# Expert results laid out for 4 KB runs a partition, blocks of one image half, and stores by image halves

### What is the reference?

```python
x = x + conv_attention(layernorm_over_channels(x))     # (4, 128, 64, 64)
t = to_tokens(x)                                       # (4, 4096, 128)
n = layernorm(t)
probs = softmax(n @ gate_w + gate_b)                   # 16 experts
top_probs, top_idx = top_k(probs, 2)                   # then scaled to the sum 1
expert_out = einsum(silu(n @ w1[e]) * (n @ w2[e]), w3[e])
t = t + sum over the two chosen experts of top_probs * expert_out
x = from_tokens(t)                                     # (4, 128, 64, 64)
```

### Which lines change?

A row of `expert_out` is numbered by image, half of the image, group n of four positions, token p of 128, position q of the group, and choice k, in this order. So partition p of a block finds its eight rows (q, k) in one run of 4 KB, where it found four runs of 1 KB, and a block holds one half (top or bottom 32 rows of pixels) of four positions instead of two whole positions. Four blocks fill half an image, which is stored by itself (1 MB) from one of four half-image buffers in the same space. The finish of a block is four additions of 128 x 128 instead of two of 128 x 256. VectorE's additions run one block ahead through a pair of images, and SyncE's loop over pairs of images is unrolled.

```diff
--- before.py
+++ after.py
@@ -202,7 +202,7 @@
 
         zr, t0 = region(big0, 4, 4, TOP * C)
         zs, t0 = region(t0, 2, 4, C)
-        img, t0 = region(t0, 2, TOK)
+        img, t0 = region(t0, 4, TOK // 2)
 
         block = ctx.enter_context(nc.Block())
 
@@ -502,33 +502,31 @@
 
             for u in range(XRING):
                 sp.wait_ge(sm(f"y_stored{u}"), ROUNDS * 32)
-            z_view = expert_out.rearrange("(t p k) c -> p t (k c)", p=128, k=TOP)
-
-            def load_results(n, u):
-                sp.dma_start(zr[:, u], z_view[:, bass.ds(n * 4, 4)]).then_inc(sm(f"z_in{u}"), 16)
-
-            def store_image(b, u):
-                sp.wait_ge(sm("z_out"), (b + 1) * NB + LAG)
-                sp.dma_start(out.rearrange("b c h w -> c b (h w)")[:, bass.ds(b, 1)].rearrange("c a n -> c (a n)"),
-                             img[:, u]).then_inc(sm(f"out_stored{u}"), 16)
+            z_view = expert_out.rearrange("(n p q k) c -> p n (q k c)", p=128, q=4, k=TOP)
+            out_halves = out.rearrange("b c (s h) w -> c b s (h w)", s=2)
+
+            def load_results(m, u):
+                sp.dma_start(zr[:, u].rearrange("p q w -> p (q w)"),
+                             z_view[:, bass.ds(m, 1)].rearrange("p a w -> p (a w)")).then_inc(sm(f"z_in{u}"), 16)
 
             for u in range(4):
                 load_results(u, u)
 
-            def image_out(b, i, last):
-                for n in range(NB):
-                    if last and n >= NB - 4:
-                        break
-                    sp.wait_ge(sm("z_added"), b * NB + n + 1)
-                    load_results(b * NB + n + 4, n % 4)
-                store_image(b, i)
-
-            with sp.Fori(0, B // 2 - 1) as it:
-                for i in range(2):
-                    image_out(it * 2 + i, i, False)
-            for i in range(2):
-                image_out(B - 2 + i, i, i == 1)
-            for u in range(2):
+            def halves_out(it, last):
+                for i in range(4):
+                    first = it * 16 + i * 4
+                    for n in range(4):
+                        if last and i == 3:
+                            break
+                        sp.wait_ge(sm("z_added"), first + n + 1)
+                        load_results(first + n + 4, n)
+                    sp.wait_ge(sm("z_out"), first + 4 + LAG)
+                    sp.dma_start(out_halves[:, bass.ds(it * 2 + i // 2, 1), i % 2].rearrange("c a n -> c (a n)"), img[:, i])\
+                        .then_inc(sm(f"out_stored{i}"), 16)
+
+            for it in range(B // 2):
+                halves_out(it, it == B // 2 - 1)
+            for u in range(4):
                 sp.wait_ge(sm(f"out_stored{u}"), 16 * B // 2 + 16)
 
 
@@ -555,7 +553,7 @@
                            allow_small_or_imprecise_dtypes=True).then_inc(sm("routing_const"), 1)
             nc.gpsimd.iota(base[:], pattern=[[CAP, E]], base=0, channel_multiplier=0,
                            allow_small_or_imprecise_dtypes=True).then_inc(sm("routing_const"), 1)
-            nc.gpsimd.iota(dest[:], pattern=[[128 * TOP, NT]], base=0, channel_multiplier=TOP,
+            nc.gpsimd.iota(dest[:, :].rearrange("p (n q s) -> p n q s", n=PT, q=PT), pattern=[[BT * TOP, PT], [TOP, PT], [TOK // 2 * TOP, 2]], base=0, channel_multiplier=4 * TOP,
                            allow_small_or_imprecise_dtypes=True).then_inc(sm("routing_const"), 1)
             nc.gpsimd.iota(tile_no, pattern=[[128, TG]], base=0, channel_multiplier=1,
                            allow_small_or_imprecise_dtypes=True).then_inc(sm("routing_const"), 1)
@@ -1622,26 +1620,26 @@
                 nc.vector.tensor_tensor(zs[:, n % 2], zr[:, n % 4, :, 0:C], zr[:, n % 4, :, C:2 * C], ALU.add)\
                     .then_inc(sm("z_added"), 1)
 
-            def finish(b, i, n):
-                dve.wait_ge(sm("z_turned"), b * NB + n + 1 + LAG)
-                for pos in (2 * n, 2 * n + 1):
-                    cells = img[:, i].rearrange("p (y a x c) -> p y a x c", a=PT, x=GA, c=PT)
-                    dst = cells[:, :, PT - 1 - pos // PT, :, PT - 1 - pos % PT]
-                    old = x1[:, bass.ds(b * TOK + pos * AG, AG)].rearrange("p (y x) -> p y x", x=GA)
-                    new = ps[:, n % 2, pos % 2 * AG:(pos % 2 + 1) * AG].rearrange("p (y x) -> p y x", x=GA)
-                    last = nc.vector.tensor_tensor(dst, old, new, ALU.add)
+            def finish(it, j):
+                dve.wait_ge(sm("z_turned"), it * 16 + j + 1 + LAG)
+                m, i, y = j % 4, j // 4, j // 4 % 2
+                cells = img[:, i].rearrange("p (y a x c) -> p y a x c", a=PT, x=GA, c=PT)
+                group = x1[:, bass.ds(it * 2 * TOK + j // 8 * TOK + m * 2 * BT, 2 * BT)].rearrange("p (q s n) -> p q s n", q=4, s=2)
+                for q in range(4):
+                    old = group[:, q, y].rearrange("p (y x) -> p y x", x=GA)
+                    new = ps[:, j % 2, q * 128:(q + 1) * 128].rearrange("p (y x) -> p y x", x=GA)
+                    last = nc.vector.tensor_tensor(cells[:, :, PT - 1 - m, :, PT - 1 - q], old, new, ALU.add)
                 last.then_inc(sm("z_out"), 1)
 
             with dve.Fori(0, B // 2) as it:
-                for i in range(2):
-                    b = it * 2 + i
+                add_pair(it * 16, 0)
+                for i in range(4):
 
                     dve.wait_ge(sm(f"out_stored{i}"), it * 16 + 16)
-                    add_pair(b * NB, 0)
-                    for n in range(NB):
-                        if n + 1 < NB:
-                            add_pair(b * NB + n + 1, n + 1)
-                        finish(b, i, n)
+                    for j in range(i * 4, i * 4 + 4):
+                        if j + 1 < 16:
+                            add_pair(it * 16 + j + 1, j + 1)
+                        finish(it, j)
 
 
 # ---- launch: one core; inputs and outputs as the reference has them ----
```

### What did one profiled run look like?

The page is one execution under the profiler, slowest core; times in us unless marked ns, Lnnn a source line. Parts: engine busy times, 40 slices in busy tenths (PEclk is TensorE's granted clock), DMA queues, the critical chain, the costliest instruction groups (busy, mean ns, idle before and its releaser), DMA issues.

```text
span 1522.2 us, 29612 instructions
## 1 busy us (share of the span) xinstructions
PE 1285.7 (84%) x8185; PEld 1100.2 (72%) x8186; DVE 672.7 (44%) x1944; ACT 602.6 (40%) x1343; POOL 594.7 (39%) x660
## 2 busy tenths in 40 slices
PE   5888988997898999999999965398887889999754
PEld 3564866786587788887887844287877889999732
DVE  5373244334422225445455465543333334444375
ACT  5453333333331224424424534154544556666400
POOL 6500200020000000007727777577777776666600
PEclk6999999999999999999999987599999999999955
DMA  7672596479389886577869416233333333333298
GB/s 66 178 253 85 169 281 179 128 224 261 116 237 290 269 263 187 179 254 232 244 197 306 150 51 215 60 98 102 85 85 85 87 92 88 84 87 80 54 344 317
DMA packets 224000, 257.35 MB, mean 169 GB/s; under 512 B 28804, under 2 KB 187146, under 8 KB 223017
## 3 DMA queue, kind: packets, MB, share of 16 engines
q1 hardware_dynamic: 207016, 222.43, 50.6%
q0 software_dynamic: 16896, 33.86, 6.5%
HBM read 153.88 MB, written 103.36 MB: 169 GB/s over the span
## 4 chain that ended last, share of the span: by engine, by line
PE 60%; DMA 11%; issue 8%; DVE 7%; POOL 6%; SPq 3%; ACT 3%; POOLq 0%; DVEq 0%; ACTq 0%
PE ps L868 19%; PE ps L988 9%; PE ps L881 6%; PE ps L998 4%; DMA arena<-conv_in 4%; PE ps L758 4%; POOL expert_out L631 3%; PE ps L774 3%; PE ps L792 3%; DMA pw_turned<-in_L_conv_w_pw_dram 2%; DMA arena<-expert_out 2%; PE ps L744 2%; POOL rows_dram L618 2%; PE ps L748 2%; PE ps L927 2%
## 5 line engine op out<-in xcount | busy, mean ns | idle before, releaser
L618 POOL DMA_INDIRECT rows_dram<-arena x256 | 250.7, 979 | 479.6 <-DVE arena L1496 367.5
L868 PE MATMUL ps<-arena 128*128 128x256 f32 x1536 | 387.5, 386 | 26.6 <-DMA arena<-conv_in 21.5
L868 PEld LDWEIGHTS ps<-arena 128*128 128x128 f32 x1536 | 286.1, 198 | 77.8 <-DMA arena<-conv_in 30.6
L631 POOL DMA_INDIRECT expert_out<-arena x272 | 268.4, 987 | 115.7 <-issue 93.4
L988 PE MATMUL ps<-arena 128*128 128x128 f32 x2176 | 268.5, 277 | 0.0
L988 PEld LDWEIGHTS ps<-arena 128*128 128x128 f32 x2176 | 255.1, 193 | 1.7 <-DVE arena L1585 0.5
L1585 DVE TENSOR_TENSOR arena<-arena,ps 128x512 f32<-128x512 f32 x136 | 93.6, 688 | 241.8 <-ACT arena L1211 238.4
L1216 ACT COPY arena<-arena 128x512 f32 x272 | 168.3, 619 | 61.1 <-DVE arena L1572 27.5
L1211 ACT ACTIVATE arena<-ps 128x512 f32<-128x512 f32 x136 | 81.2, 597 | 176.2 <-PE ps L988 175.4
L998 PE MATMUL ps<-arena 128*128 x1088 | 144.0, 275 | 0.4 <-issue 0.4
L591 POOL TENSOR_TENSOR x<-arena,cols 128x256 f32<-128x256 f32 x64 | 44.3, 743 | 236.4 <-DMA arena<-in_x_dram 236.4
(11 more groups left out here) (162 smaller groups left out, 1603.7 us busy)
## 6 DMA issues: line engine op xcount, KB each, us to landing
arena<-windows SPq DMA_DIRECT2D x192, 256.0 KB
conv_in<-arena SPq DMA_DIRECT2D x24, 1156.0 KB, 10.0
arena<-conv_in SPq DMA_DIRECT2D x192, 144.5 KB
conv_out<-arena SPq DMA_DIRECT2D x192, 128.0 KB
arena<-conv_out SPq DMA_DIRECT2D x24, 1024.0 KB, 7.7
arena<-rows_dram SPq DMA_DIRECT2D x272, 65.0 KB
arena<-expert_out SPq DMA_DIRECT2D x32, 512.0 KB, 5.3
arena<-in_x_dram SPq DMA_DIRECT2D x16, 512.0 KB, 4.9
```

Of the source, the lines that this page charges most:

```text
L618: nc.gpsimd.indirect_dma_start(rows_dram[:, :], bass.IndirectOffsetOnAxis(ap=slot[:, b % 2, k, t:t + 1], axis=0), tokrows[:, b % 2, t], No ...
L631: nc.gpsimd.indirect_dma_start(expert_out[:, :], bass.IndirectOffsetOnAxis(ap=xrow[:, u, k, C:C + 1].bitcast(I32), axis=0), yr[:, u % YRIN ...
L868: product = nc.tensor.matmul(ps[:, g % 2, 0:AG], band[:, u, dy * PT * BW * 2 + dx:(dy + 1) * PT * BW * 2:2], grid[:, dy:dy + GA, dx:dx + G ...
```

### What were the times without the change?

| | before |
|---|---|
| median of 3 runs (lowest to highest) | 1526.43 us (1521.35 to 1527.73) |
| the profiled execution's own time | 1524.11 us |
| its span | 1522.2 us |
| mean granted TensorE clock | 0.931 |
| PE busy | 1285.7 us (84%) |
| DVE busy | 672.7 us (44%) |
| ACT busy | 602.6 us (40%) |
| POOL busy | 594.7 us (39%) |
| DMA | 257.35 MB, mean 169 GB/s |

### Faster or slower?

Change in run time: -0.45%.

| | before | after |
|---|---|---|
| median (lowest to highest), 14 runs each | 1524.49 us (1517.22 to 1532.12) | 1517.2 us (1514.04 to 1521.61) |
| ratio, 95% interval | | 0.9955 (0.9934 to 0.9977) |
| span of the profiled execution | 1522.2 us | 1513.7 us |
| last stage: first load of results to the end of the span | 75.6 us | 70.6 us |
| its three parts: to the first addition / to the issue of the last store / to the end | 4.0 / 64.9 / 6.7 us | 3.6 / 62.7 / 4.3 us |

The account below looks back on a forecast made before the run. In the last stage (75.6 us) VectorE and DMA were taken as limits lying together. Terms 2.3 + 3 + 4 - 3 were given as about 6.5 us saved, checked by a DMA bound; forecast 1520 us, range 1513 to 1527.

Parts of the forecast that it names:

- The four terms: Last stage: last store 2.3 us, breaks 3 us, stalls 4 us saved, finer additions 3 us added; stated sum about 6.5 us.
- The last store halves: End of the last stage: the last store carries one MB less, at 451 GB/s, saving 2.3 us.
- 4 KB runs load faster: Last stage's loads of results: about 390 GB/s at share 1.10, so 16.8 MB take 43 us instead of 48.
- a bound of bytes over rate: Check on the last stage: loads 43 us, stores 18.6 us, some 6 us at the ends, 68 instead of 75.6 us.
- Two of the three breaks: Between images in the last stage, the next addition no longer waits for the last finish: about 3 us saved.
- Stalls behind the stores: VectorE's idle time behind image stores: perhaps 1 us each, but six of them, so 10 us become 6.
- Four additions of 128x128 a block: Finishing a block on VectorE: 0 to 0.3 us more, likely 0.1, so 3 us over 32 blocks.
- The strongest way to a slower kernel: Fixed cost per 128x128 addition: VectorE needs 1.9 us a block, 12 us more, kernel 1530 us; slower had chance 0.05.

Follow-up runs that it names:

- run 131: Not a follow-up run: the words say that a 4 KB run of bytes takes 131 cycles, an estimate, beside 35 for a 1 KB run.

### Why was the prediction right in its sum, and not in its terms?

The main cause: the 4 KB runs (the bytes that one partition loads in one piece) raised the rate of queued loads from 348 to 421 GB/s, and the half-image stores let that rate shorten the stage, besides halving the last store. Each by itself does little. The last stage, from the first load of results to the end, took 75.6 us before; 76.6 us with the 4 KB runs alone; 74.3 us with all of the change but the 4 KB runs; 79.7 us with all of it but the half stores; 70.6 us with the whole change. With the change as a whole the kernel took 1517.2 us instead of 1524.49 (ratio 0.9955, 0.9934 to 0.9977). The stages are of one execution each. By the ratios over all executions the kernel without the half stores lies clear of the change (1.0013, 0.9983 to 1.0042); the one without the 4 KB runs does not (0.9982, 0.996 to 1.0003). With eight load buffers in place of four the run length shows in the ratios too: 0.9904 (0.9877 to 0.993) in 4 KB runs, 0.9975 (0.9951 to 0.9999) in 1 KB runs.

- Total: forecast 6.5 us less in the stage and 1520 us; the stage lost 5.0 us and the median 7.3 us, 1517.2 us. The forecast of a small gain, near half a per cent, came true, but the terms that it was added up from did not, so that the near hit was in good part luck. (The four terms, 2.3, 3, 4 and -3, make 6.3 us and not 6.5.)
- The last store halves and saves 2.3 us: right. From the issue of the last store to the end it took 6.7 us before and 4.3 us after, 4.3 us with the 1 KB runs put back and 6.7 us with the whole-image stores put back, so that this term belongs to the half stores alone.
- 4 KB runs load faster: right in kind and low in size. Forecast was 390 GB/s at a share of 1.10, scaled from the loads of the input x (333 GB/s at 0.92, which makes 398); measured 421 GB/s at 1.03. The share is the mean busy share of the 16 DMA engines. With the 1 KB runs put back the stage grew by 3.7 us. But the forecast let this term work by itself, by a bound of bytes over rate. The 4 KB runs alone, in the kernel before, made the stage no shorter (76.6 against 75.6 us): between stores VectorE needs 1.5 us for a block and the loads fell to 333 GB/s at share 0.89, and behind a 2 MB store VectorE waited 3.8 to 4.5 us instead of 3.4 to 3.6.
- Two of the three breaks, in which VectorE's next addition waits for the last finish of an image, go and save 3 us: wrong. Each break shows as 1.06 us of idle time in the profile before (0.34 and 0.72 us behind TensorE), so two came to 2.1 us and not 3. VectorE's idle time behind TensorE did fall, from 3.5 to 0.7 us, and the part from the first addition to the last store by 2.2 us, which looks like the forecast come true. But with the breaks put back the stage took 70.7 us instead of 70.6: the waits for loads, without the first, fell from 11.1 to 9.6 us in exchange. The break was time in which loads caught up, so it could not be added to the other terms.
- Stalls behind the stores shrink from 10 to 6 us, 1 us for each of six half stores: wrong. They were 10.5 us before and 10.4 us after, 1.57 to 2.06 us behind five of the six half stores. With eight load buffers instead of four all waits for loads but the first fell from 11.1 to 6.1 us and the stage to 64.7 us. So 5 us of these waits hung on the four buffers: behind a half store the DMA engines fell to 266 GB/s for 2 us, and with eight buffers they held 421 GB/s across a store of the steady part.
- Four additions of 128x128 a block cost VectorE about 3 us more in all than two of 128x256: wrong in size. They were busy for 34.3 us in all, before 34.2 us. The strongest way to a slower kernel, a fixed cost for each of the smaller additions, did not show.
- The errors cancelled: 3 us for the breaks and 4 us for the stalls were forecast and did not come as such, 3 us for VectorE were charged and not paid, and the faster loads, which the sum held only in the check by bytes over rate beside it, brought 3.7 us. Of these the rest of the change took 1.0 us back between the first addition and the last store.

By parts, the 5.0 us are: with all of the change but the 4 KB runs, 2.4 us less at the end and 1.0 us more between the first addition and the last store; the 4 KB runs on top of them, 0.4 us less to the first addition and 3.2 us less up to the last store (62.7 instead of 65.9 us).

A core that streams alone reaches about 425 GB/s, bounded by its 16 DMA engines, says the Trainium skill, HBM Reference, section "Specifications (TRN2)". The trace agrees for the loads of 4 KB runs, with 421 GB/s; a window of 2 us in the last store before showed more, 451 GB/s. The Trainium skill, DMA: Bandwidth & Descriptors, section "Why small descriptors are slow (HBM only)", gives a fixed cost of about 3 cycles for each packet beside one cycle for 32 bytes. By that term, with one packet for each run, a 1 KB run takes 35 cycles and a 4 KB run 131, which makes 4 KB runs 7% faster (an estimate from that section of the Trainium skill). The trace shows 348 against 421 GB/s, 21%: the direction agrees, and the measured size decides.

What stays open: why the DMA engines fall to some 265 GB/s behind a store when only a few loads are queued. It was seen with four buffers behind half stores (266) and whole stores (264), and with eight buffers behind the first store alone (257). The trace shows a part of it. A load reports its end in sixteen updates of its semaphore, and VectorE's wait ends with the last. For the first load behind a 2 MB store the sixteen came within 0.4 to 0.6 us with 1 KB runs (kernel before, three stores), but over 1.4 to 2.1 us with the 4 KB runs alone, and over 2.3 to 2.7 us with all of the change but the half stores. The 2 MB store itself landed 7.8 to 8.3 us behind its issue in all three. So behind a 2 MB store some parts of a load in 4 KB runs came late; why they did was not found. SyncE's unrolled loop was not put back by itself.

### What carries over to other kernels?

A faster transfer shortens a loop only where the loop waits for transfers: read first, window by window, whether the DMA share drops while the consumer is busy all the time (then the consumer sets the pace) or the consumer waits. Terms of one loop that hide behind each other, such as breaks of one engine and waits for another, must not be added; put one back alone and see whether the other shrinks. Where waits follow a store that is issued ahead of the next loads, let the loads run further ahead: four more load buffers were worth 5.9 us here.

### What did the runs show of the hardware that was not expected?

- Loads of 512 KB moved 348 to 349 GB/s at a share of 1.10 in runs of 1 KB a partition, and 421 GB/s at 1.02 to 1.03 in runs of 4 KB.
- Four additions of 128x128 with a strided result took VectorE 1.07 us a block, as two of 128x256 did: one takes 391 ns in the mean instead of 615, and they overlap.
- A DMA share near 1 was not full speed: 264 GB/s stood beside a share of 0.92 behind a 2 MB store, and 421 beside 1.02 with loads queued.
- A 2 MB store with 4 KB loads behind it kept VectorE waiting for up to 6.0 us, where with 1 KB loads it was 3.6 us at most. The sixteen semaphore updates of the first load behind it were 2.3 to 2.7 us apart there, against 0.4 to 0.6 us.
